# Four graph layers on eight cores: seven places for the adjacency in the first layer and eight in the fourth

## The chip, the cores and the metric

The kernel runs on one Trainium2 chip, on all 8 of its cores. Each core computes one element of the batch, and no core exchanges data with another. The metric is the device time of one execution in microseconds, which is that of the slowest core. Of several runs the median is taken.

## What is computed

For each batch element there is a state x of 1024 nodes by 256 features and an adjacency matrix adj of 1024 by 1024. Four graph layers follow each other; each normalizes x, takes the positive part, and adds its result to x:

```python
h = jnp.maximum(_layernorm(x, axis=-1), 0.0)
x = x + _L0_gnn_ref(h, adj, ...)   # weight = adj * exp(q @ k.T), rows divided by their sum, times value
h = jnp.maximum(_layernorm(x, axis=-1), 0.0)
x = x + _L1_gnn_ref(h, adj, w)     # (adj @ h) @ w
h = jnp.maximum(_layernorm(x, axis=-1), 0.0)
x = x + _L2_gnn_ref(h, adj, W)     # relu of concat(h, adj @ h / deg) @ W.T
h = jnp.maximum(_layernorm(x, axis=-1), 0.0)
x = x + _L3_gnn_ref(h, adj, ...)   # below
```

The fourth layer weighs the adjacency anew and applies the result twice:

```python
e = leaky_relu(sj[:, None, :] + si[:, :, None] + ab[0], negative_slope=0.2)
alpha_matrix = A * jnp.exp(e)
transition = alpha_matrix / (jnp.sum(alpha_matrix, axis=-1, keepdims=True) + 1e-12)
for k in range(3):
    H = H + Xk @ Wk[k] + bk[k]
    Xk = transition @ Xk
return relu(H)
```

## The kernel before

Every matrix product is made of three TensorE passes over operands that are split into a high and a low part (`three`, L931 to L933): high by high, high by low, low by high. ScalarE makes the high part by a cast, VectorE the low part by a subtraction. The order of the work on each engine is written out by hand in strings of step names (`FIRST_PE`, `WEIGHTS_ACT` and so on), and semaphores tie the engines together. The change leaves these strings alone.

The adjacency is stored transposed and is loaded in 16 pieces of 512 KB, each a pair of 128-row blocks by 512 columns. Loads 0 to 7 serve the first layer, loads 8 to 15 bring the same eight pieces again for the fourth. In the first layer a piece is used three times: VectorE multiplies the exponentials by it (`product`, L792), ScalarE casts it into `a_hi` (`adj_hi`, L525) and VectorE subtracts to get `a_lo` (`split_adj`, L806). The split matrix then serves layers two and three. In the fourth layer, for each piece v, ScalarE writes two exponentials into `a_work` (`exp3`, L581), VectorE takes their maximum with a bound and multiplies by the adjacency (`product3`, L817, two instructions a piece), ScalarE casts the pair into `a_hi` (`w_split`, L587), VectorE makes `a_lo` (L825), and TensorE runs the weighed pass `V` v over it (`weighed`, `agg`). The fifth weighed pass, the first of the second half, also waits for all eight copies of a projection (`g1_copy`, L592), which stand between those steps in ScalarE's order.

All adjacency loads go out on SP's queue, which holds SP's other transfers too: x, the weights, the column transfers `si_row` of the fourth layer (L336, L338), and the stores of the result. `adj_in` has two places, so load s goes to place s % 2, and from load 2 on SP waits until that place has been read (`freed`):

```python
if s <= 9:
    sp.wait_ge(mul_done, 2 * (s - 1))
    sp.wait_ge(alo_done, s - 1)
else:
    sp.wait_ge(mul3_done, 2 * (s - 9))
```

Loads 8 and 9 go out when the residual of the first layer is read (`res_read`, L1). Loads 10 to 15 stand behind the two column transfers and each waits for the product over the piece that lay in its place. Memory for the matrices is laid out by hand in a slab of 124 KB for each partition; `x_in`, `adj_in` and the split weights `wm`, `w1`, `w2` and `wk10` lie outside it in room of their own. GpSimd splits the later weights (`split_weights`, L424 and L425) and makes the norms' factors.

The start waits for x on SP's queue and for wq_raw on ScalarE's queue: TensorE's first useful products (L904) need wq_raw.

Of the kernel before, what the change touches and what calls it, by code (L numbers as in the profile page):

```python
# [5 lines left out]
F32 = mybir.dt.float32  # L6
F32R = mybir.dt.float32r
# [69 lines left out]
def gnn_program(nc, x_d, adjT_d, Wq_bq_d, Wk_d, small_d, WvT_d, bv_d, w1_d, w2_d, wv3T_d, wk2_d, wk10_d, bk3_d, out_d):  # L77
    ctx = ExitStack()
    with ctx:
# [7 lines left out]
        base = -(-nc.sbuf_base // 32) * 32  # L87
        sb("slab", [P, 124 * KB // 4])

# [42 lines left out]

        x_in = sb("x_in", [P, NB, D])
        x = at("x", [P, NB, D], F32, 108 * KB)
        r_hi = [sb(f"r{k}_hi", [P, NB, RW], F32R) for k in range(2)]
        r_lo = [sb("r0_lo", [P, NB, D], F32R), at("r1_lo", [P, NB, D], F32R, 116 * KB)]
        adj_in = sb("adj_in", [P, 2, 2, CH])


        wm = [sb(f"wm_{s}", [P, FB, D], F32R) for s in ("hi", "lo")]  # L140
        wv = [sb(f"wv_{s}", [P, FB, RW], F32R) for s in ("hi", "lo")]
        w1 = [sb(f"w1_{s}", [P, FB, D], F32R) for s in ("hi", "lo")]
        w2 = [sb(f"w2_{s}", [P, FB, 2 * D], F32R) for s in ("hi", "lo")]
        wk2 = [sb(f"wk2_{s}", [P, FB, RW], F32R) for s in ("hi", "lo")]
        wk10 = [sb(f"wk10_{s}", [P, FB, 2 * D], F32R) for s in ("hi", "lo")]

# [33 lines left out]
        stored = sem("stored")  # L180
        adj_loaded = [sem("adj_loaded0"), sem("adj_loaded1")]
        warm_set = sem("warm_set")
# [90 lines left out]
        def chunk(c):  # L273
            return slice(c * CH, (c + 1) * CH)

        def halves(w):
            return w.rearrange("(a p) n -> p a n", p=P)
# [8 lines left out]
        def _(sp):  # L286
            def load_adj(s):


                c, pair_of = s % 8 // 4, s % 4  # L290
                src = adjT_d.rearrange("(a m p) n -> a p m n", m=2, p=P)[pair_of][:, :, chunk(c)]
                sp.dma_start(adj_in[:, s % 2], src).then_inc(adj_loaded[s % 2], 16)

            def freed(s):


                if s <= 9:
                    sp.wait_ge(mul_done, 2 * (s - 1))
                    sp.wait_ge(alo_done, s - 1)
                else:  # L300
                    sp.wait_ge(mul3_done, 2 * (s - 9))
# [57 lines left out]
        def _(pool):  # L359
# [91 lines left out]
        def _(act):  # L451
# [62 lines left out]
            def adj_hi(v):  # L514


                mb, n = pair(v)
                act.wait_ge(adj_loaded[v % 2], 16 * (v // 2 + 1))
# [6 lines left out]
                sc.copy(a_hi[:, mb, n], adj_in[:, v % 2]).then_inc(ahi_done, 1)  # L525

# [85 lines left out]
        def _(dve):  # L612
# [168 lines left out]
            def adj_loads(s):  # L781

                dve.wait_ge(adj_loaded[s % 2], 16 * (s // 2 + 1))

            def product(t):

                c, m = divmod(t, NB)
                adj = adj_in[:, t // 2 % 2, t % 2]
# [11 lines left out]
            def split_adj(v):  # L800

                mb, n = pair(v)
                if v == 0:
                    dve.wait_ge(setup_p, SETUP_WV)
                dve.wait_ge(ahi_done, v + 1)
                ve_.tensor_tensor(a_lo[:, mb, n], adj_in[:, v % 2], a_hi[:, mb, n].bitcast(F32),  # L806
                                  ALU.subtract).then_inc(alo_done, 1)

            def product3(v):
# [5 lines left out]
                for m in range(mb.start, mb.stop):  # L815
                    dve.wait_ge(e3_done, 2 * v + m - mb.start + 1)
                    ve_.scalar_tensor_tensor(out=a_work[:, m, n], in0=a_work[:, m, n], scalar=esj[:, m:m + 1],  # L817
                                             in1=adj_in[:, v % 2, m - mb.start], op0=ALU.max,
                                             op1=ALU.mult).then_inc(mul3_done, 1)
# [385 lines left out]
```

## Time and profile before

| | us |
|---|---|
| median of 3 runs | 212.67 |
| lowest and highest of them | 211.29, 214.25 |
| the profiled execution | 210.59 |
| its span on the slowest core (core 5) | 208.8 |
| spans of the eight cores | 204.8 to 208.8 |
| TensorE busy on core 5 | 200.6 |
| VectorE, ScalarE, GpSimd busy on core 5 | 128.8, 98.3, 60.0 |

The profile is of one execution. The span runs from a core's first instruction to its last; 1.79 us of the execution lie outside it. TensorE's busy time holds its pipelined matmuls, whose ends are modelled, so a busy TensorE is not one at its peak.

### The profile page before, as it was taken

What the parts mean: (1) busy time and instruction counts of PE and PEld (TensorE: products, weight loads), DVE (VectorE), ACT (ScalarE), POOL (GpSimd) and SP (SyncE); (2) the same over time, 40 slices, a digit from 0 to 9 for tenths busy, and PEclk for the clock granted to TensorE, in tenths of its full rate; (3) what the DMA queues carried; (4) which work ended last, traced back from release to release, by engine and by line L of the source; (5) the groups of instructions that cost most, each with busy time, mean ns of one, the idle gap of its engine ahead of it and who ended that gap; (6) DMA issues with size and microseconds to landing.
All of it is one profiled execution on the core that took longest, in us unless ns stands there. A gap on an engine that the chain in (4) does not pass through costs nothing.

```text
span 208.8 us, 3621 instructions; the slowest of 8 cores (204.8 to 208.8 us)
## 1 busy us (share of the span) xinstructions
PE 200.6 (96%) x1336; PEld 184.2 (88%) x1336; DVE 128.8 (62%) x317; ACT 98.3 (47%) x215; POOL 60.0 (29%) x113
## 2 busy tenths in 40 slices
PE   7997999999999999999999999999999969999993
PEld 7876889989989988888988899998889969999993
DVE  4394479695878696257752209987487599330832
ACT  2327576475548635125482301479898685030000
POOL 1319600000045207917289004462000000067000
PEclk9999999999999999999999999999999988999999
DMA  5970002333032843200000000000066740000131
GB/s 157 272 166 35 3 0 83 111 93 120 6 104 95 227 153 110 92 0 0 0 3 0 3 0 0 3 2 27 27 161 172 187 137 0 0 3 0 43 110 50
DMA packets 9457, 14.40 MB, mean 69 GB/s; under 512 B 728, under 2 KB 4448, under 8 KB 9440
## 3 DMA queue, kind: packets, MB, share of 16 engines
q1 hardware_dynamic: 8752, 13.64, 22.6%
q10 hardware_dynamic: 688, 0.53, 1.1%
q8 instruction: 11, 0.18, 0.3%
q14 instruction: 6, 0.05, 0.1%
HBM read 13.11 MB, written 1.05 MB: 68 GB/s over the span
## 4 chain that ended last, share of the span: by engine, by line
PE 78%; DMA 9%; DVE 6%; ACT 2%; POOL 2%; issue 1%; ACTq 0%; DVEq 0%; POOLq 0%
PE ps L931 25%; PE ps L933 25%; PE ps L932 25%; DMA adj_in<-adjT_dram 6%; DMA wq_raw<-wq_bq_dram 3%; DVE a_work L817 3%; PE ps L950 2%; POOL rstd L374 1%; DVE ht_lo L672 1%; ACT h L469 1%; PE ps L904 1%; ACT terms L592 1%; ACT a_hi L587 0%; DVE bn L650 0%; POOL nmr L376 0%
## 5 line engine op out<-in xcount | busy, mean ns | idle before, releaser
L931 PE MATMUL ps<-r_hi,a_hi 128*128 128x258 f32 (+1 forms) x192 | 55.5, 289 | 2.0 <-ACT terms L592 1.8
L932 PE MATMUL ps<-r_lo,a_hi 128*128 128x256 f32 x192 | 54.8, 285 | 0.0
L933 PE MATMUL ps<-r_hi,a_lo 128*128 128x258 f32 (+1 forms) x192 | 54.7, 285 | 0.0
L931 PEld LDWEIGHTS ps<-r_hi,a_hi 128*128 128x128 f32 x192 | 36.9, 192 | 2.5 <-ACT terms L592 2.0
L932 PEld LDWEIGHTS ps<-r_lo,a_hi 128*128 128x128 f32 x192 | 37.1, 193 | 0.1
L933 PEld LDWEIGHTS ps<-r_hi,a_lo 128*128 128x128 f32 x192 | 37.0, 193 | 0.0
L372 POOL TENSOR_SCALAR ve<-mv 128x1 f32<-128x1 f32 x24 | 5.2, 218 | 72.5 <-DVE mv L644 71.5
L469 ACT ACTIVATE h<-x,nmr,rstd 128x256 f32<-128x256 f32 x24 | 14.4, 613 | 23.4 <-POOL nmr L376 23.4
L931 PE MATMUL ps<-r_hi,p_hi 128*128 128x258 f32 x64 | 18.0, 282 | 0.0
L933 PE MATMUL ps<-r_hi,p_lo 128*128 128x258 f32 x64 | 18.0, 282 | 0.0
L932 PE MATMUL ps<-r_lo,p_hi 128*128 128x256 f32 x64 | 18.0, 281 | 0.0
L374 POOL TENSOR_TENSOR rstd<-ve,minus_half 128x1 f32<-128x1 f32 x24 | 15.4, 640 | 2.0
L554 ACT ACTIVATE p_work<-ps,g 128x512 f32<-128x512 f32 x16 | 11.0, 688 | 8.9 <-PE ps L933 8.2
L388 POOL TENSOR_TENSOR r_lo<-terms,r_hi 128x256 fp32r<-128x256 f32 x4 | 2.7, 690 | 41.4 <-ACT r_hi L598 41.4
L797 DVE TENSOR_TENSOR p_lo<-p_work,p_hi 128x512 fp32r<-128x512 f32 x16 | 10.9, 689 | 5.9 <-ACT p_hi L560 5.8
L817 DVE SCALAR_TENSOR_TENSOR a_work<-a_work,esj,adj_in 128x512 f32<-128x512 f32 x16 | 11.2, 750 | 5.3 <-DMA adj_in<-adjT_dram 3.8
L792 DVE TENSOR_TENSOR p_work<-p_work,adj_in 128x512 f32<-128x512 f32 x16 | 10.9, 688 | 3.7 <-ACT p_work L554 3.7
L931 PE MATMUL ps<-ht_hi,t_hi 128*128 128x512 f32 x32 | 12.9, 402 | 0.0
L775 DVE SCALAR_TENSOR_TENSOR u<-ps,rden,terms 128x256 f32<-128x256 f32 x8 | 3.9, 482 | 14.4 <-PE ps L933 14.4
L931 PE MATMUL ps<-a_hi,r_hi 128*128 128x512 f32 x32 | 12.7, 397 | 0.0
L933 PE MATMUL ps<-a_hi,r_lo 128*128 128x512 f32 x32 | 12.6, 394 | 0.0
L560 ACT CAST p_hi<-p_work 128x512 fp32r<-128x512 f32 x16 | 9.8, 618 | 6.0 <-DVE p_work L792 6.0
(137 smaller groups left out, 499.8 us busy)
## 6 DMA issues: line engine op xcount, KB each, us to landing
adj_in<-adjT_dram SPq DMA_DIRECT2D x16, 512.0 KB, 4.3
x_in<-x_dram SPq DMA_DIRECT2D x4, 256.0 KB, 6.3
w_raw<-w_dram SPq DMA_DIRECT2D x1, 512.0 KB, 3.9
wk_raw<-wk_dram SPq DMA_DIRECT2D x1, 512.0 KB, 6.3
si<-si_row SPq DMA_DIRECT2D x2, 256.0 KB, 3.4
out_dram<-x SPq DMA_DIRECT2D x1, 512.0 KB, 2.9
bk_raw<-bk_dram SPq DMA_DIRECT2D x1, 384.0 KB, 7.0
wq_raw<-wq_bq_dram ACTq DMA_DIRECT2D x1, 257.0 KB, 6.9
```

The costliest lines, as they stand in the source:

```text
L372: gp.tensor_scalar(ve[:, j:j + 1], mv[:, j, 1:2], LN_EPS, 1.0, ALU.add, ALU.mult).then_inc(ve_done, 1)
L374: gp.tensor_tensor(rstd[:, j:j + 1], ve[:, j:j + 1], minus_half[:], ALU.pow).then_inc(rstd_done, 1)
L469: sc.activation(h[:, (q - 1) % HRING], src[:, j], ACT.Relu, bias=nmr[:, j:j + 1], scale=rstd[:, j:j + 1]).then_inc(h_done, 1)
L554: sc.activation(p_work[:, t % RING], ps[:, S_BANK + t % 2], ACT.Exp, bias=g[:, m:m + 1]).then_inc(exp_done, 1)
L560: sc.copy(p_hi[:, t % RING], p_work[:, t % RING]).then_inc(phi_done, 1)
L792: ve_.tensor_tensor(p_work[:, t % RING], p_work[:, t % RING], adj, ALU.mult).then_inc(mul_done, 1)
L797: ve_.tensor_tensor(p_lo[:, t % RING], p_work[:, t % RING], p_hi[:, t % RING].bitcast(F32), ALU.subtract).then_inc(plo_done, 1)
L817: ve_.scalar_tensor_tensor(out=a_work[:, m, n], in0=a_work[:, m, n], scalar=esj[:, m:m + 1], in1=adj_in[:, v % 2, m - mb.start], op0=ALU.m ...
L931: mm(out, a_hi_, b_hi, start=first, stop=False)
L932: mm(out[:, 0:b_lo.shape[-1]], a_hi_, b_lo, start=False, stop=False)
L933: return mm(out, a_lo_, b_hi, start=False, stop=last)
L950: last = nc.tensor.transpose(ps[:, tr_bank(l, j), blk(fb)], h[:, q % HRING, blk(fb)], ident[:])
```

## The change

The change gives the adjacency more places in memory. The slab grows to 164 KB, and `x_in`, `w1`, `w2`, `wk10` and `wm` move into it beside or on top of the new places. `adj_in` has seven places (124 to 152 KB); places 2 to 6 share their room with `w1`, `w2` and `wk10`, which GpSimd writes after the first layer. In the fourth layer the eight pieces go to places 0 and 1, to two places in the room of `x_in`, to one in the room of `wm`, and to places 2, 3 and 4 once `w1` and `w2` have been used. Each load of a layer has a semaphore of its own.

```diff
-        x_in = sb("x_in", [P, NB, D])
+        adj_in = at("adj_in", [P, 7, 2, CH], F32, 124 * KB)
+        x_in = at("x_in", [P, NB, D], F32, 152 * KB)
+        adj_x = at("adj_x", [P, 2, 2, CH], F32, 152 * KB)
...
-        adj_in = sb("adj_in", [P, 2, 2, CH])
+        adj_m = at("adj_m", [P, 2, CH], F32, 160 * KB)
...
-        wm = [sb(f"wm_{s}", [P, FB, D], F32R) for s in ("hi", "lo")]
+        wm = [at(f"wm_{s}", [P, FB, D], F32R, (160 + 2 * n) * KB) for n, s in enumerate(("hi", "lo"))]
...
+        w1 = [at(f"w1_{s}", [P, FB, D], F32R, (132 + 2 * n) * KB) for n, s in enumerate(("hi", "lo"))]
+        w2 = [at(f"w2_{s}", [P, FB, 2 * D], F32R, (136 + 4 * n) * KB) for n, s in enumerate(("hi", "lo"))]
...
+        wk10 = [at(f"wk10_{s}", [P, FB, 2 * D], F32R, (144 + 4 * n) * KB) for n, s in enumerate(("hi", "lo"))]
...
-        adj_loaded = [sem("adj_loaded0"), sem("adj_loaded1")]
+        adj_loaded = [sem(f"adj_loaded{k}") for k in range(NV)]
...
+        def adj_at(s):
+
+            if s < NV:
+                return adj_in[:, s % 7]
+            return (adj_in[:, 0], adj_in[:, 1], adj_x[:, 0], adj_x[:, 1], adj_m[:],
+                    adj_in[:, 2], adj_in[:, 3], adj_in[:, 4])[s - NV]
...
-                sp.dma_start(adj_in[:, s % 2], src).then_inc(adj_loaded[s % 2], 16)
+                sp.dma_start(adj_at(s), src).then_inc(adj_loaded[s % NV], 16)
...
             def graph():
 
-                for s in range(2, 8):
-                    freed(s)
+                for s in range(2, 7):
                     load_adj(s)
+                sp.wait_ge(mul_done, 2)
+                sp.wait_ge(alo_done, 1)
+                load_adj(7)
                 later_weights()
                 sp.wait_ge(res_read, L1)
-
-                for s in range(8, 10):
-                    freed(s)
+                for s in range(NV, NV + 5):
+                    load_adj(s)
+                sp.wait_ge(res_done, L1 + NB)
+                load_adj(NV + 5)
+                sp.wait_ge(pj_done, 2 * NB)
+                for s in range(NV + 6, 2 * NV):
                     load_adj(s)
                 sp.wait_ge(setup_p, SETUP_P)
                 for c in range(2):
                     si_row(c)
-                for s in range(10, 16):
-                    freed(s)
-                    load_adj(s)
...
                     pool.wait_ge(w_more_loaded, 16 * N_W_MORE)
+                    pool.wait_ge(mul_done, NT)
+                    pool.wait_ge(alo_done, NV)
                     pool.wait_ge(tlo_done, 4)
```

The readers of the adjacency (`product`, `split_adj`, `adj_hi`, `product3`) take their operand from `adj_at` and wait for `adj_loaded` of their piece.

Two places of SP's queue show the new order. First, SP's queue from the first adjacency load to the first load of the later weights; x_in, wv_raw, bv_row and w_raw are inputs, and alo_done and mul_done count VectorE's splits and products. Before:

```order
L292 DMA adj_in<-adjT_dram 128x2x512
L352 DMA wv_raw<-wv3T_dram 128x2x256
L353 DMA bv_row<-bv_dram 128x256
L292 DMA adj_in<-adjT_dram 128x2x512
L292 DMA adj_in<-adjT_dram 128x2x512 [waits alo_done,mul_done] x6
L330 DMA w_raw<-w_dram 128x2x256 [waits s_done]
```

Now:

```order
L301 DMA adj_in<-adjT_dram 128x2x512
L354 DMA wv_raw<-wv3T_dram 128x2x256
L355 DMA bv_row<-bv_dram 128x256
L301 DMA adj_in<-adjT_dram 128x2x512 x6
L301 DMA adj_in<-adjT_dram 128x2x512 [waits alo_done,mul_done]
L332 DMA w_raw<-w_dram 128x2x256 [waits s_done]
```

Five loads that waited now follow load 1 directly; load 7 alone still waits.

Second, SP's queue from the second round of adjacency loads to the first store; the si rows are the column transfers, res_read, res_done and pj_done count work of the layers before, and mul3_done counts the fourth layer's products. Before:

```order
L292 DMA adj_in<-adjT_dram 128x2x512 [waits alo_done,mul_done,res_read]
L292 DMA adj_in<-adjT_dram 128x2x512 [waits alo_done,mul_done]
L336 DMA si_row<-si_rows 4x128 [waits si_read,setup_p]
L338 DMA si_55<-si_row 128x512 [waits si_written]
L336 DMA si_row<-si_rows 4x128 [waits si_read]
L338 DMA si_55<-si_row 128x512 [waits si_written]
L292 DMA adj_in<-adjT_dram 128x2x512 [waits mul3_done] x6
L343 DMA out_dram<-x 128x4x256 [waits out_done]
```

Now:

```order
L301 DMA adj_in<-adjT_dram 128x2x512 [waits res_read]
L301 DMA adj_in<-adjT_dram 128x2x512
L301 DMA adj_x<-adjT_dram 128x2x512 x2
L301 DMA adj_m<-adjT_dram 128x2x512
L301 DMA adj_in<-adjT_dram 128x2x512 [waits res_done]
L301 DMA adj_in<-adjT_dram 128x2x512 [waits pj_done]
L301 DMA adj_in<-adjT_dram 128x2x512
L338 DMA si_row<-si_rows 4x128 [waits si_read,setup_p]
L340 DMA si_55<-si_row 128x512 [waits si_written]
L338 DMA si_row<-si_rows 4x128 [waits si_read]
L340 DMA si_55<-si_row 128x512 [waits si_written]
```

All eight loads of the fourth layer now stand ahead of the column transfers, and none of them waits for a product of that layer.

## Rows read from the trace of the kernel before

**Rows 1.** Spans of the cores: us from first to last instruction, granted clock.
```profile
core 1: 208.1 us, clock 1.000
...
core 5: 208.8 us, clock 0.991
core 6: 206.7 us, clock 1.000
core 7: 204.8 us, clock 1.000
```

**Rows 2.** Chain of waits, core 5, fourth layer: start us, us, what.
```profile
153.44 5.60 DMA adj_in<-adjT_dram
...
160.51 6.01 DMA adj_in<-adjT_dram
```

**Rows 3.** TensorE in order of time, core 5: start, us, line, shape, idle before.
```profile
167.46 0.28 PE L933 MATMUL ps<-r_hi,a_lo 128*128 128x258 f32 x1
169.57 0.39 PE L931 MATMUL ps<-r_hi,a_hi 128*128 128x258 f32 x1 [1.83 <-ACT terms L592]
...
170.92 0.42 PE L932 MATMUL ps<-r_lo,a_hi 128*128 128x256 f32 x1
...
174.15 0.32 PE L932 MATMUL ps<-r_lo,a_hi 128*128 128x256 f32 x1
```

**Rows 4.** Stretch 165 to 175 us: busy time by engine, clock; core 5, then 7.
```profile
165.00:175.00 10.00, 8.16 (x55) 7.96 (x55) 8.17 (x12) 5.37 (x8) 0.00 (x0) 0.83 0.43 123
165.00:175.00 10.00, 10.00 (x84) 9.81 (x83) 9.51 (x15) 7.33 (x12) 0.00 (x0) 1.00 0.31 95
```

**Rows 5.** VectorE in order of time, fourth layer: cores 5, 7 and 1.
```profile
150.67 2.74 DVE L817 SCALAR_TENSOR_TENSOR a_work<-a_work,esj,adj_in 128x512 f32<-128x512 f32 x4 [1.36 <-ACT a_work L581]
...
182.15 0.16 DVE L753 SCALAR_TENSOR_TENSOR den<-esi,ps 128x2 f32<-128x2 f32 x1 [2.97 <-PE ps L933]
...
150.45 2.74 DVE L817 SCALAR_TENSOR_TENSOR a_work<-a_work,esj,adj_in 128x512 f32<-128x512 f32 x4 [1.35 <-ACT a_work L581]
...
178.14 0.16 DVE L753 SCALAR_TENSOR_TENSOR den<-esi,ps 128x2 f32<-128x2 f32 x1 [1.47 <-PE ps L933]
...
152.75 2.74 DVE L817 SCALAR_TENSOR_TENSOR a_work<-a_work,esj,adj_in 128x512 f32<-128x512 f32 x4 [1.36 <-ACT a_work L581]
...
181.43 0.16 DVE L753 SCALAR_TENSOR_TENSOR den<-esi,ps 128x2 f32<-128x2 f32 x1 [1.23 <-PE ps L933]
```

**Rows 6.** In order of time, core 5: third projection's last copy, first column transfer.
```profile
119.66 0.37 ACT L498 COPY terms<-ps 128x256 f32<-128x256 f32 x1 [0.75 <-PE ps L933]
...
143.23 0.34 SPq L336 DMA_DIRECT2D si_row<-si_rows  x1
```

**Rows 7.** Waits of TensorE on core 6: us in total, times, longest.
```profile
PE ps L904 <- DMA wq_raw<-wq_bq_dram: 1.6, 1, 1.6
...
PE ps L931 <- ACT terms L592: 0.2, 1, 0.2
```

**Rows 8.** ScalarE in order of time, core 1, first layer.
```profile
45.65 1.05 ACT L525 CAST a_hi<-adj_in 128x1024 fp32r<-128x1024 f32 x1 [1.67 <-DMA adj_in<-adjT_dram]
```

**Rows 9.** Waits of TensorE on core 1.
```profile
PE ps L931 <- ACT p_work L554: 0.8, 1, 0.8
```

**Rows 10.** SP's queue in order of time, core 5: loads 1 to 7.
```profile
6.72 55.01 SPq L292 DMA_DIRECT2D adj_in<-adjT_dram  x7
```

**Rows 11.** Two early stretches, core 5: last columns clock, DMA share, GB/s.
```profile
8.00:16.00 8.00, 7.17 (x41) 5.70 (x39) 5.84 (x25) 2.08 (x7) 2.05 (x5) 1.00 0.84 213
16.00:30.00 14.00, 13.13 (x78) 11.23 (x79) 8.02 (x20) 9.44 (x21) 8.02 (x12) 1.00 0.03 10
```

**Rows 12.** In order of time, core 5: VectorE in the first layer, GpSimd's first split.
```profile
39.25 0.68 DVE L792 TENSOR_TENSOR p_work<-p_work,adj_in 128x512 f32<-128x512 f32 x1
...
73.77 2.35 DVE L806 TENSOR_TENSOR a_lo<-adj_in,a_hi 128x1024 fp32r<-128x1024 f32 x2
...
83.78 0.61 POOL L424 CAST w_hi<-w_raw 128x512 fp32r<-128x512 f32 x1
```

More of the change, by code:

```diff
@@ L87, in gnn_program @@
         base = -(-nc.sbuf_base // 32) * 32
-        sb("slab", [P, 124 * KB // 4])
+        sb("slab", [P, 164 * KB // 4])
         def at(name, shape, dt, off):
@@ L136, in gnn_program @@
         r_lo = [sb("r0_lo", [P, NB, D], F32R), at("r1_lo", [P, NB, D], F32R, 116 * KB)]
-        adj_in = sb("adj_in", [P, 2, 2, CH])
-        wm = [sb(f"wm_{s}", [P, FB, D], F32R) for s in ("hi", "lo")]
+        adj_m = at("adj_m", [P, 2, CH], F32, 160 * KB)
+        wm = [at(f"wm_{s}", [P, FB, D], F32R, (160 + 2 * n) * KB) for n, s in enumerate(("hi", "lo"))]
         wv = [sb(f"wv_{s}", [P, FB, RW], F32R) for s in ("hi", "lo")]
-        w1 = [sb(f"w1_{s}", [P, FB, D], F32R) for s in ("hi", "lo")]
-        w2 = [sb(f"w2_{s}", [P, FB, 2 * D], F32R) for s in ("hi", "lo")]
+        w1 = [at(f"w1_{s}", [P, FB, D], F32R, (132 + 2 * n) * KB) for n, s in enumerate(("hi", "lo"))]
+        w2 = [at(f"w2_{s}", [P, FB, 2 * D], F32R, (136 + 4 * n) * KB) for n, s in enumerate(("hi", "lo"))]
         wk2 = [sb(f"wk2_{s}", [P, FB, RW], F32R) for s in ("hi", "lo")]
-        wk10 = [sb(f"wk10_{s}", [P, FB, 2 * D], F32R) for s in ("hi", "lo")]
+        wk10 = [at(f"wk10_{s}", [P, FB, 2 * D], F32R, (144 + 4 * n) * KB) for n, s in enumerate(("hi", "lo"))]
         bv_row = sb("bv_row", [P, D])
@@ L291, in load_adj @@
                 src = adjT_d.rearrange("(a m p) n -> a p m n", m=2, p=P)[pair_of][:, :, chunk(c)]
-                sp.dma_start(adj_in[:, s % 2], src).then_inc(adj_loaded[s % 2], 16)
[L294 to L301, printed above, removed]
+                sp.dma_start(adj_at(s), src).then_inc(adj_loaded[s % NV], 16)
             def graph():
-                for s in range(2, 8):
-                    freed(s)
+                for s in range(2, 7):
                     load_adj(s)
+                sp.wait_ge(mul_done, 2)
+                sp.wait_ge(alo_done, 1)
+                load_adj(7)
                 later_weights()
                 sp.wait_ge(res_read, L1)
-                for s in range(8, 10):
-                    freed(s)
+                for s in range(NV, NV + 5):
[4 more added lines that the diff above has]
+                for s in range(NV + 6, 2 * NV):
                     load_adj(s)
@@ L517, in adj_hi @@
                 mb, n = pair(v)
-                act.wait_ge(adj_loaded[v % 2], 16 * (v // 2 + 1))
+                act.wait_ge(adj_loaded[v], 16)
                 if v == 0:
@@ L524, in adj_hi @@
                     act.wait_ge(setup_v, SETUP_V)
-                sc.copy(a_hi[:, mb, n], adj_in[:, v % 2]).then_inc(ahi_done, 1)
+                sc.copy(a_hi[:, mb, n], adj_at(v)).then_inc(ahi_done, 1)
             def t_split(v):
@@ L781, in adj_loads @@
             def adj_loads(s):
-                dve.wait_ge(adj_loaded[s % 2], 16 * (s // 2 + 1))
+                dve.wait_ge(adj_loaded[s % NV], 16 * (s // NV + 1))
             def product(t):
                 c, m = divmod(t, NB)
-                adj = adj_in[:, t // 2 % 2, t % 2]
+                adj = adj_at(t // 2)[:, t % 2]
                 if t % 2 == 0:
@@ L805, in split_adj @@
                 dve.wait_ge(ahi_done, v + 1)
-                ve_.tensor_tensor(a_lo[:, mb, n], adj_in[:, v % 2], a_hi[:, mb, n].bitcast(F32),
+                ve_.tensor_tensor(a_lo[:, mb, n], adj_at(v), a_hi[:, mb, n].bitcast(F32),
                                   ALU.subtract).then_inc(alo_done, 1)
@@ L817, in product3 @@
                     ve_.scalar_tensor_tensor(out=a_work[:, m, n], in0=a_work[:, m, n], scalar=esj[:, m:m + 1],
-                                             in1=adj_in[:, v % 2, m - mb.start], op0=ALU.max,
+                                             in1=adj_at(NV + v)[:, m - mb.start], op0=ALU.max,
                                              op1=ALU.mult).then_inc(mul3_done, 1)
```

## The prediction

> **What bounds the kernel now.** I read four views in this order: spans of the cores, chain of waits, TensorE's rows in order of time, and the same stretch on another core. The spans [rows 1] show that the time is that of the slowest of eight cores that do equal work: core 5 ends at 208.8 us, core 1 at 208.1, core 6 at 206.7, core 7 at 204.8. A gain counts only down to the next slowest core.
>
> On core 5 the chain [rows 2] leaves TensorE in one place alone after the start, in the fourth layer: from a landed pair of adjacency blocks through VectorE's product, back through a freed place, the next load on SP's queue (5.60 and 6.01 us from the product's end to the landing), the next product, ScalarE's split and the copy of a projection queued behind it (L592), and only then TensorE. The reader should see that these are two rounds of the same loop: two places, eight loads, so six of them wait for a product to free a place. TensorE's rows [rows 3] show what comes of it: the matmul that starts at 167.46 has its successor at 169.57, where neighbours stand 0.12 us apart, so 1.99 us are lost (the row itself books 1.83 us idle and names ScalarE's copy). Then 15 matmuls take from 170.92 to 174.15, 0.215 us apiece where 0.119 is usual: 3.23 us for 1.79, another 1.44 us. The granted clock is 0.83 over that stretch of 10 us [rows 4], which is 3.4 us at the lower level of 1.2 GHz and the rest at 2.4; what went before it is the gap.
>
> Core 7 is the control. It runs the same program, and in the same stretch its TensorE is busy 10.00 of 10.00 us at clock 1.00 [rows 4]. From its first adjacency product of the layer to the first denominator after the last weighed pass (150.45 to 178.14) it needs 27.69 us; core 5 needs 31.48 (150.67 to 182.15), core 1 28.68 (152.75 to 181.43) [rows 5]. So core 5 loses 3.79 us, of which 1.99 + 1.44 = 3.43 are named above, and core 1 loses 0.99. Core 7 loses nothing at TensorE, though it too had two places: ScalarE and VectorE can keep pace, and 27.69 us is what TensorE's own work costs there.
>
> **The change part by part.** *Fourth layer.* The six waits for freed places go. Loads 8 to 12 are issued one behind the other once the first layer's residual is read, load 13 after the second layer's output projection, 14 and 15 after the third layer's projection. The last copy behind that projection runs at 119.66 us, and the first of the column transfers that now stand behind these waits on SP's queue left at 143.23 [rows 6]: 23 us of slack, so I price the added waits at nothing. If that cover were gone, the layer's first exponential, which waits for those transfers, would be late one for one. All pairs are then in place before the first product, five of them by far. What is late next? TensorE itself, as on core 7. I take each core's stage down to core 7's 27.69 us: minus 3.8 us on core 5, minus 1.0 on core 1. For core 6 the waits list 0.2 us of TensorE behind the copy [rows 7]; I take minus 0.3. Bounds: 0 (core 7) to 3.8 (core 5) for any one core.
>
> *First layer.* Loads 2 to 6 no longer wait for a product and a split, load 7 only for the first of each. On core 5 nobody waited for an adjacency block here. On core 1 ScalarE did once: 1.67 us before 45.65, for pair 3 [rows 8], and TensorE stood 0.8 us behind an exponential [rows 9]. I take minus 0.8 for core 1 and nothing for the rest; bounds 0 and 1.67.
>
> *The five early loads.* Before, SP issued its second load at 6.72 us and the next six over the 55 us that follow [rows 10]; now five follow within some 2 us. That is 5 x 512 KB = 2.62 MB on top of what is in the queue. The DMA engines ran at 0.84 busy and 213 GB/s from 8 to 16 us, and at 0.03 from 16 to 30 [rows 11]. At 213 GB/s the addition takes 12.3 us and fills that empty stretch, to about 28 us. Pair 2 is first used by the product at 39.25 us [rows 12]. All weights and x that the start waits for were issued on SP's queue before these loads. So the loads are in time and cost nothing by this reckoning. Their possible price is at the start: TensorE waited for wq_raw 1.6 us on core 6 [rows 7], with loads on both queues; a core that lags may now meet a neighbour's longer backlog. Bounds: 0 to three more waits of that size (below, in the last rival); I take 0, since before, too, both queues were full while wq_raw was on its way.
>
> *Weights and x in shared room.* GpSimd's first split of the later weights (83.78 us) gains two waits, for the last product and the last split of the first layer; VectorE's last two splits start at 73.77 and end at 76.1 [rows 12], 7.7 us earlier. Nothing is queued ahead that would change this: cost nothing. The sixteen loads, the engines' instructions and their order stay; only VectorE's and ScalarE's wait targets differ, eight semaphores with one count each in place of two.
>
> *Sum for this execution.* Core 5: 208.8 - 3.8 = 205.0. Core 1: 208.1 - 1.0 - 0.8 = 206.3. Core 6: 206.7 - 0.3 = 206.4. Core 7 stays at 204.8. The slowest is now core 6 or 1, at 206.4: the span shrinks by 2.4 us. The execution as a whole took 210.59 us, 1.79 above its span, so 208.2.
>
> *From there to the median.* The median shown is 212.67, 2.08 above the profiled execution. Of what differs from core to core in it, adjacency waits make up 3.8 us (layer four) and 0.8 (layer one), the start about 1.5 (first products of the layer lie between 150.45 and 152.75, less the 0.8). By that share three quarters of the 2.08, 1.6, might go with the waits; with a start that stays as it is I take 1.3. So 212.67 - 2.4 - 1.3 = 209.0 us, 1.7% down.
>
> **The rivals.** A difference of 2% (4.25 us; below 208.4 or above 216.9) is about what a measurement of this kernel can tell from no change.
>
> *Everything above the profiled execution was adjacency wait.* Then the median of the new kernel stands near this execution's corrected 208.2, and lower where the slowest core starts less late; core 7's 204.8 + 1.79 = 206.6 would be the floor. I take 207.9: faster by 2.2%. For it: one such gap brought 1.99 us and the slow clock behind it 1.44 us more, and a run with two gaps would be some 3.4 us longer, which is near the whole distance from 210.59 to the highest run of 214.25. Against: the trace shows the late starts of cores 1 and 6, which the change doesn't reach.
>
> *The slowest core is slow at its start.* If the median run's slowest core is one like core 6 or 1, late by its first loads and hardly waiting in layer four, then it gains 0.3 to 1.8 us: 212.67 - 1.0 = 211.7, the same within 2%. For it: core 1's first product comes 2.3 us after core 7's, and it is the second slowest core with only 1.0 us lost in layer four. Against: in the one execution shown the slowest core is the one with the long waits.
>
> *The early loads hurt the start: slower.* Place: TensorE's first products, which wait for wq_raw on ScalarE's queue, and the norms, which wait for x. If a core starts some microseconds after its neighbours, these loads now run beside 2.62 MB more from each of them. Price: x, wq_raw and wv_raw, which the start needs one after the other, each late by what wq_raw costs on core 6, 3 x 1.6 = 4.8 us on the slowest core: 209.0 + 4.8 = 213.8. It decides from 3.7 us on, where it eats the whole forecast gain. For it: TensorE's wait for wq_raw on core 6 shows that this load is already late there. Against: on each core's own queues nothing is put ahead of what the start needs.
> The Trainium skill (HBM Reference, Specifications) states that the two cores of a pair share one memory's bandwidth, about 358 GB/s each when both stream, which speaks for this rival; by that figure 2.62 MB would take an estimated 7.3 us, and the row of 213 GB/s, with all eight cores loading, is well below it, so no run here shows whether the neighbour or the queue sets the rate.
>
> That the change doesn't do what it says I give no chance of its own: the new order has the loads without the waits.
>
> **How the numbers follow.** Forecast (208.4 to 211.0) 0.46; everything goes, 207.9: 0.36; slow start, 211.7: 0.12; slower than before, 213.8: 0.06, half of it beyond 2% if several cores meet it. So faster 0.36, same 0.46 + 0.12 + 0.03 = 0.61, slower 0.03. Downward the range takes the first rival and some 0.9 us beyond, as cores 6 and 1 could start as core 7 does: 207.0, still above the floor of 206.6. Upward it reaches the slow start: 211.8.
>
> **What would show it right or wrong.** Right: in the fourth layer VectorE waits for no adjacency load on any core, TensorE is busy 10.00 of 10.00 us at clock 1.00 where core 5 had 8.16, every core needs 27.7 us from first product to first late denominator, and the slowest core is one that started late. The DMA share from 16 to 30 us rises from 0.03 to over 0.5. Wrong: a TensorE wait for wq_raw above 1.6 us or later first products in layer four would speak for the slower rival; a gap still standing before the fifth weighed pass, with ScalarE's copy as releaser, would mean that the adjacency was not what held that copy.

## The result, and the profile after

| | before | changed |
|---|---|---|
| median of 6 executions each | 212.08 us | 208.97 us |
| ratio, 95% interval | | 0.9849 (0.9809 to 0.9888) |
| the same, measured a second time | 212.04 us | 210.80 us |
| ratio, 95% interval | | 0.9889 (0.9820 to 0.9959) |

The first measurement meets the forecast of 209.0 us; the second, on another occasion, is 1.8 us above it. Both lie within 2% of before and inside the forecast range. What separates the two is the subject of half the experiments. The profiled execution of the changed kernel took 211.38 us, more than its median: core 5 in it is a core that started late. The medians are of all executions, while the ratios leave out those more than 1.5% above the fastest of their kernel, such as the profiled one and the few in which one half of the chip ran at a lower clock (226.72 us of the changed kernel, 220.04 us of the kernel "all behind wq" below).

Spans of the cores, us from first to last instruction, and mean granted clock, to be held against [rows 1]:

```profile
core 0: 205.4 us, clock 1.000
core 1: 204.8 us, clock 1.000
core 2: 204.9 us, clock 1.000
core 3: 204.7 us, clock 0.999
core 4: 204.7 us, clock 1.000
core 5: 209.6 us, clock 0.992
core 6: 205.6 us, clock 1.000
core 7: 205.4 us, clock 1.000
```

Seven cores end within 0.9 us of one another, where those of before lay between 204.8 and 208.8. Core 5 ends 4.0 us behind the next. First the stage that the change was expected to mend: VectorE in order of time, core 5 and then core 0, first adjacency product of the fourth layer and first late denominator, as in [rows 5].

```profile
155.51 2.74 DVE L821 SCALAR_TENSOR_TENSOR a_work<-a_work,esj,adj_in 128x512 f32<-128x512 f32 x4 [1.35 <-ACT a_work L585]
161.05 2.74 DVE L821 SCALAR_TENSOR_TENSOR a_work<-a_work,esj,adj_x 128x512 f32<-128x512 f32 x4
...
182.94 0.16 DVE L757 SCALAR_TENSOR_TENSOR den<-esi,ps 128x2 f32<-128x2 f32 x1 [2.04 <-PE ps L937]
...
151.36 2.74 DVE L821 SCALAR_TENSOR_TENSOR a_work<-a_work,esj,adj_in 128x512 f32<-128x512 f32 x4 [1.35 <-ACT a_work L585]
...
178.79 0.16 DVE L757 SCALAR_TENSOR_TENSOR den<-esi,ps 128x2 f32<-128x2 f32 x1 [2.05 <-PE ps L937]
```

182.94 - 155.51 = 27.43 us on core 5 and 178.79 - 151.36 = 27.43 us on core 0; the other six lie within 0.1 us of that. Before, it was 27.7 us on the best core and 31.5 on the worst. VectorE's waits list no adjacency load on any core. So the late core is late before the layer begins, and its stage is as short as the others'. The same three stretches on core 5 and then on core 0 (busy time of the engines, and last the clock, DMA share and GB/s), as in [rows 4, 11]:

```profile
8.00:16.00 8.00, 4.76 (x19) 3.61 (x18) 2.52 (x10) 1.27 (x5) 1.03 (x2) 0.79 0.99 269
16.00:30.00 14.00, 12.35 (x71) 10.17 (x71) 8.04 (x30) 6.80 (x17) 9.06 (x14) 1.00 0.58 185
165.00:175.00 10.00, 10.00 (x87) 10.00 (x86) 9.62 (x14) 9.12 (x14) 0.00 (x0) 1.00 0.01 2
...
8.00:16.00 8.00, 6.87 (x39) 5.62 (x39) 5.69 (x25) 2.14 (x7) 1.49 (x3) 1.00 1.02 275
16.00:30.00 14.00, 12.83 (x77) 10.70 (x76) 7.82 (x24) 9.41 (x20) 8.61 (x14) 1.00 0.64 182
165.00:175.00 10.00, 10.00 (x86) 10.00 (x85) 9.34 (x15) 7.41 (x13) 0.00 (x0) 1.00 0.01 2
```

The third row of each is the stage mended: TensorE busy 10.00 of 10.00 us at clock 1.00 where core 5 had 8.16 at 0.83, and the DMA engines idle where they had been 0.43 busy. The second row shows the early loads in the stretch that was empty. The first row tells the two cores apart: core 5 does 4.76 us of products in 8 us, at clock 0.79. TensorE in order of time at that place, core 5 and core 0:

```profile
11.81 3.52 PE L908 MATMUL ps<-wq_raw,wk_raw 128*128 128x257 f32 x8 [3.24 <-DMA wq_raw<-wq_bq_dram]
...
9.35 2.00 PE L908 MATMUL ps<-wq_raw,wk_raw 128*128 128x257 f32 x8 [0.66 <-DMA wq_raw<-wq_bq_dram]
```

Core 5's first weight product starts 2.46 us later, behind 3.24 us of waiting for wq, and then its eight matmuls take 3.52 us where core 0's take 2.00. From there to the first product of the fourth layer core 5 needs 155.51 - 11.81 = 143.70 us and core 0 151.36 - 9.35 = 142.01: 1.69 us more. On the six other cores this distance is 141.95 to 142.09 us. A clock of 0.79 over the 8 us means some 3.4 us at the lower of the two clock levels, 1.2 GHz, behind the wait, and half of that, 1.7 us, is what a busy engine loses by it. So the 4.15 us between the two cores are 2.46 of late data and 1.69 of clock. SyncE's own queue on core 5, in order of time (the loads 1 to 7, as [rows 10], and the loads of the fourth layer, with the column transfer of [rows 6]):

```profile
7.05 32.03 SPq L301 DMA_DIRECT2D adj_in<-adjT_dram  x7
...
85.16 0.88 SPq L301 DMA_DIRECT2D adj_in<-adjT_dram  x2
...
108.28 17.07 SPq L301 DMA_DIRECT2D adj_in<-adjT_dram  x3
148.07 0.34 SPq L338 DMA_DIRECT2D si_row<-si_rows  x1
```

The last load of adjacency is out by 125.4 us (108.28 + 17.07), 22.7 us before the column transfer: the slack that the forecast priced at nothing is there.

### The profile page after: what moved, and what is told of

Its sections match the earlier page's. It is cut to its first block, busy times and chain, and to the rows that moved or that the text cites. A ratio compares the mean times of both kernels' runs of the same rounds, so it can differ in the third digit from the quotient of the medians.

```text
span 209.6 us, 3615 instructions; the slowest of 8 cores (204.7 to 209.6 us)
## 1 busy us (share of the span) xinstructions
PE 199.8 (95%) x1336; PEld 183.2 (87%) x1336; DVE 128.6 (61%) x317; ACT 98.2 (47%) x215; POOL 60.0 (29%) x113
## 4 chain that ended last, share of the span: by engine, by line
PE 87%; DMA 5%; DVE 3%; POOL 2%; issue 1%; ACT 1%; ACTq 0%; POOLq 0%; DVEq 0%
PE ps L935 28%; PE ps L937 27%; PE ps L936 27%; DMA wq_raw<-wq_bq_dram 5%; PE ps L954 2%; PE ps L908 2%; POOL rstd L376 1%; ACT h L473 1%; POOL nmr L378 0%; DVE bn L654 0%; ACT ht_hi L481 0%; POOL rstd L398 0%; PE ps L920 0%; ACTq L459 0%; DVE u L779 0%
## 5 line engine op out<-in xcount | busy, mean ns | idle before, releaser
L935 PE MATMUL ps<-r_hi,a_hi 128*128 128x258 f32 (+1 forms) x192 | 54.6, 284 | 0.0
L936 PE MATMUL ps<-r_lo,a_hi 128*128 128x256 f32 x192 | 54.0, 281 | 0.0
L937 PE MATMUL ps<-r_hi,a_lo 128*128 128x258 f32 (+1 forms) x192 | 54.0, 281 | 0.0
L936 PEld LDWEIGHTS ps<-r_lo,a_hi 128*128 128x128 f32 x192 | 36.3, 189 | 0.1
L937 PEld LDWEIGHTS ps<-r_hi,a_lo 128*128 128x128 f32 x192 | 36.2, 189 | 0.0
L935 PEld LDWEIGHTS ps<-r_hi,a_hi 128*128 128x128 f32 x192 | 36.1, 188 | 0.1
L936 PE MATMUL ps<-a_lo,r_hi 128*128 128x512 f32 x32 | 12.6, 392 | 0.0
```

The costliest lines, as they stand in the source:

```text
L935: mm(out, a_hi_, b_hi, start=first, stop=False)
L936: mm(out[:, 0:b_lo.shape[-1]], a_hi_, b_lo, start=False, stop=False)
L937: return mm(out, a_lo_, b_hi, start=False, stop=last)
```

## The experiments

Each kernel was timed in five rounds against the kernel before, in three groups on three chips: the first four rows of the table, the next four and the last three. The kernel before had medians of 212.04, 211.87 and 212.94 us in them. Waits, stages and the cores at a low clock are of one profiled execution of each; the last column counts all executions but that of 220.04 us. Where the fourth layer waits as before ("first layer alone", "before + both"), the clock can fall there as well as at the start.

```
                         median   ratio (95% interval)     stage of layer 4  wait for wq   cores at clock   executions with
                         us                                us, eight cores   us, longest   0.992 or lower   such a core
the change, again        210.80   0.9889 (0.9820-0.9959)   27.4              2.3           3                5 of 6
fourth layer alone       210.28   0.9896 (0.9839-0.9954)   27.4              2.7           1                4 of 6
first layer alone        211.61   1.0005 (0.9970-1.0041)   27.4 to 30.6      1.1           0                11 of 12
early loads held         210.60   0.9883 (0.9818-0.9948)   27.4              2.1           1                4 of 6
all behind wq            208.31   0.9839 (0.9808-0.9870)   27.4              1.7           0                0 of 5
four places in layer 4   210.50   0.9948 (0.9921-0.9976)   27.4              2.8           3                11 of 12
more warm-up             208.43   0.9851 (0.9818-0.9884)   27.4              1.0           0                1 of 6
behind wq + warm-up      208.21   0.9839 (0.9810-0.9869)   27.4              0             0                0 of 6
the same, again          208.29   0.9798 (0.9764-0.9832)   27.4              0.6           0                0 of 6
before + both            211.39   0.9940 (0.9905-0.9974)   27.6 to 29.3      0.8           0                4 of 12
fourth layer + both      209.89   0.9861 (0.9828-0.9894)   27.4              0.7           0                0 of 6
```

**The change again.** No edit.

> The changed kernel once more, beside the experiments on the same chip. Main theory (the gain is the fourth layer's waits): 0.985 of before, within 0.004; in the profile 27.4 us on every core from the first product of the fourth layer to the first late denominator. Rival (the five early loads cost the start): TensorE's wait for wq_raw is over 2 us on one core or more, where the kernel before had at most 1.6.

210.80 us. Of its six executions five have a core with a mean clock of 0.992 or lower, and take 210.2 to 212.8 us; the one that has none takes 208.07. In the first measurement the four executions between 207.75 and 209.14 us have none. The ratio is at the edge of the main theory's range, and the rival's sign, a wait over 2 us (2.3), is there too, so this run alone doesn't tell the two apart. In the profile the stage is 27.4 us on every core, so it is not the fourth layer that makes the difference. It is the start. There are eight profiled executions with the change in both layers (the first measurement's, and seven of the table's, without the four that have one part of it or none). In them the 56 cores whose clock is above 0.992 all end 196.1 us after their first weight product starts, to within 0.25 us. Of the eight other cores six take 1.7 us more, and two 2.4 and 3.6.

**The fourth layer alone.** The first layer's loads wait for freed places as before.

```diff
-                for s in range(2, 7):
-                    load_adj(s)
-                sp.wait_ge(mul_done, 2)
-                sp.wait_ge(alo_done, 1)
-                load_adj(7)
+                for s in range(2, 8):
+                    sp.wait_ge(mul_done, 2 * (s - 1))
+                    sp.wait_ge(alo_done, s - 1)
+                    load_adj(s)
```

> The fourth layer's part alone: the memory layout and the late loads are those of the change, loads 2 to 7 wait for a product and a split of the first layer as before. Main theory: 0.986 of before (within 0.004), 27.4 us for the fourth layer's stage on every core, ScalarE waits now and then for a block in the first layer. Rival (early loads cost the start): faster than the whole change by 1 us or more and no wait for wq_raw above 1.6 us.

210.28 us, ratio 0.9896: the whole change's, within the intervals, as the main theory had it. And late starts are here too, without any early load, where the rival expected no wait above 1.6 us. TensorE's first weight product, on core 1 and then core 2:

```profile
11.22 3.24 PE L907 MATMUL ps<-wq_raw,wk_raw 128*128 128x257 f32 x7 [2.57 <-DMA wq_raw<-wq_bq_dram]
...
11.48 2.00 PE L907 MATMUL ps<-wq_raw,wk_raw 128*128 128x257 f32 x8 [2.70 <-DMA wq_raw<-wq_bq_dram]
```

and the stretch that follows, on the same two cores:

```profile
11.00:15.00 4.00, 3.78 (x12) 2.94 (x12) 1.09 (x3) 0.94 (x3) 0.00 (x0) 0.57 0.83 254
...
11.00:15.00 4.00, 3.52 (x24) 3.25 (x24) 1.65 (x5) 1.94 (x6) 0.00 (x0) 1.00 0.92 231
```

(Core 1's row is of the time to 14 us and leaves out the last of its eight matmuls; all eight take 3.66 us.) Two cores wait about equally long, 2.57 and 2.70 us; one falls to the lower level behind it and one stays at 1.00. Core 1's first product of the fourth layer comes at 154.90 us and core 2's at 153.51:

```profile
154.90 2.74 DVE L820 SCALAR_TENSOR_TENSOR a_work<-a_work,esj,adj_in 128x512 f32<-128x512 f32 x4 [1.36 <-ACT a_work L584]
...
153.51 2.74 DVE L820 SCALAR_TENSOR_TENSOR a_work<-a_work,esj,adj_in 128x512 f32<-128x512 f32 x4 [1.35 <-ACT a_work L584]
```

143.68 us from the one place to the other against 142.03: the clock alone costs 1.65 us, which is core 5's 1.69 of above found again. A core is late by as much as its wq; one whose clock falls as well is late by some 1.7 us more, or by the 2.4 and 3.6 us of above.

**The first layer alone.** Two loads of the fourth layer go out early; the other six wait for the product two pieces earlier, as before. The pieces keep their eight rooms; only the waits are those of two places.

```diff
-                for s in range(NV, NV + 5):
-                    load_adj(s)
-                sp.wait_ge(res_done, L1 + NB)
-                load_adj(NV + 5)
-                sp.wait_ge(pj_done, 2 * NB)
-                for s in range(NV + 6, 2 * NV):
+                for s in range(NV, NV + 2):
                     load_adj(s)
...
                     si_row(c)
+                sp.wait_ge(res_done, L1 + NB)
+                sp.wait_ge(pj_done, 2 * NB)
+                for s in range(NV + 2, 2 * NV):
+                    sp.wait_ge(mul3_done, 2 * (s - NV - 1))
+                    load_adj(s)
```

> The first layer's part alone: loads 2 to 7 as in the change, but in the fourth layer two loads early and the other six each behind a product, as before. Main theory: 0.997 to 1.000 of before, fourth layer's stage between 27.7 and 31.5 us from core to core, with TensorE gaps and slow clock on some. Rival (the first layer's waits made up half of the gain): 0.992. Rival (early loads cost the start): 1.005 or more.

211.61 us, ratio 1.0005: no gain that the interval of 0.4% shows, neither from the first layer nor from the new layout of memory. VectorE in the fourth layer on core 0:

```profile
151.49 2.74 DVE L821 SCALAR_TENSOR_TENSOR a_work<-a_work,esj,adj_in 128x512 f32<-128x512 f32 x4 [1.35 <-ACT a_work L585]
...
158.49 2.74 DVE L821 SCALAR_TENSOR_TENSOR a_work<-a_work,esj,adj_x 128x512 f32<-128x512 f32 x4 [1.40 <-DMA adj_x<-adjT_dram]
...
165.44 1.41 DVE L821 SCALAR_TENSOR_TENSOR a_work<-a_work,esj,adj_m 128x512 f32<-128x512 f32 x2 [1.86 <-DMA adj_m<-adjT_dram]
...
173.92 1.42 DVE L821 SCALAR_TENSOR_TENSOR a_work<-a_work,esj,adj_in 128x512 f32<-128x512 f32 x2 [0.89 <-DMA adj_in<-adjT_dram]
...
182.10 0.16 DVE L757 SCALAR_TENSOR_TENSOR den<-esi,ps 128x2 f32<-128x2 f32 x1 [1.24 <-PE ps L937]
```

The waits are back, and the stage is 182.10 - 151.49 = 30.61 us, 3.2 more than with the places. The cause of the fourth layer's loss is thereby shown in both directions: taken away in one kernel, put back in another.

**Early loads held.** The whole change, but loads 2 to 6 wait for ScalarE's first cast of adjacency, past 30 us.

```diff
             def graph():
 
+                sp.wait_ge(ahi_done, 1)
                 for s in range(2, 7):
                     load_adj(s)
```

> The whole change, but loads 2 to 6 are held until ScalarE has cast the first block (some 28 us), so that nothing runs beside the start that did not before. Main theory (the early loads cost nothing): the same time as the whole change within 0.4 us. Rival (they cost the start): 1 to 2 us less than the whole change, and TensorE's longest wait for wq_raw falls to 1.6 us or less.

210.60 us, ratio 0.9883 against the whole change's 0.9889: holding the loads gives nothing back that shows. The intervals, 0.7% to either side, could hide a gain of 1 us, so the profile has to decide. TensorE's first weight product on core 6, and the stretch behind it:

```profile
10.76 3.69 PE L909 MATMUL ps<-wq_raw,wk_raw 128*128 128x257 f32 x8 [2.05 <-DMA wq_raw<-wq_bq_dram]
```

```profile
11.00:15.00 4.00, 4.00 (x15) 3.17 (x15) 1.09 (x3) 1.24 (x5) 0.00 (x0) 0.59 0.98 190
```

The DMA engines are 0.98 busy from 11 to 15 us with none of the five loads issued, and the wait and the slow clock are there; four of the six executions have a core with such a clock. What fills the queue is what the kernel before put there too: loads 0 and 1, wv3 and bv.

**All behind wq.** SyncE issues these, too, only when the first weights, wk and wq, have landed (the small load that the expectation names as a third is not waited for).

```diff
+            sp.wait_ge(qk_loaded, 16 * N_QK)
             load_adj(0)
             sp.dma_start(wv3_raw[:], halves(wv3T_d)).then_inc(wv3_loaded, 16)
             sp.dma_start(bv_row[:], bv_d.partition_broadcast(P)).then_inc(bv_loaded, 16)
             load_adj(1)
```

> The whole change, but SyncE issues no adjacency load, wv3 or bv before the three loads of the first weights (small, wk, wq) have landed. Everything behind that is as in the changed kernel. Theory (the late start is wq's transfer sharing the DMA engines with what SyncE issues behind x: adjacency, wv3, bv): TensorE's wait for wq falls to at most 1.0 us on every core, no core runs at 1.2 GHz between 9 and 20 us, and the ratio falls to 0.975 to 0.983 (207 to 208.5 us). Rival (x's four loads, wk and wv alone fill the engines until wq lands, or wq's latency varies by itself): waits from 0.5 to 3 us as in the changed kernel, clock falls on some core in half of the runs, ratio 0.985 to 0.992. Second rival (adjacency now lands too late for the first layer's casts, first at 32 us): ScalarE waits for adjacency; not expected, since the loads go out by about 11 us.

208.31 us, in the first theory's range; the ratio of 0.9839 lies just outside the ranges of both theories. The longest wait for wq is 1.7 us, not the 1.0 expected; whether x and wv cause what is left, or wq's time varies by itself, was not tried. On core 6, which has that wait, the stretch behind it reads:

```profile
11.00:15.00 4.00, 3.53 (x25) 3.18 (x24) 2.59 (x10) 1.94 (x6) 0.00 (x0) 1.00 0.57 81
```

Clock 1.00, and of the executions that the ratio keeps none has a core at 0.992 or lower. The kernel with four places, next, was timed on the same chip and has the start of the changed kernel and the same stage of the fourth layer: it has such a core in 11 of 12 executions and takes 2.2 us more, with intervals that lie apart. Against the changed kernel's own two ratios, 0.9849 and 0.9889, measured at other times, the intervals overlap.

wq itself, from issue to landing, on the slowest core of the changed kernel and of this one (last the KB and the us to landing):

```profile
wq_raw<-wq_bq_dram ACTq DMA_DIRECT2D x1, 257.0 KB, 10.0
...
wq_raw<-wq_bq_dram ACTq DMA_DIRECT2D x1, 257.0 KB, 8.7
```

The Trainium skill (DMA: Bandwidth & Descriptors, Queues, rings and completion order) says that each DMA engine takes turns among the queues for which it has work, packet by packet. By that rule, what SyncE has queued delays wq on ScalarE's queue although it stands on another. The traces agree as far as they go: wq's longest time to landing is 7.8 to 8.7 us in the five profiled kernels that hold SyncE's loads behind it, and 9.0 to 10.0 us in five of the eight that do not (7.8 to 8.4 in the other three). Each of these is one execution, so it is the count of executions with a fallen clock, and the time, that carry the result.

**Four places in the fourth layer.** Four loads early, four wait for the product four pairs ahead, behind the column transfers. The rooms stay eight here too; only the waits are those of four places.

```diff
-                for s in range(NV, NV + 5):
+                for s in range(NV, NV + 4):
                     load_adj(s)
...
+                for s in range(NV + 4, 2 * NV):
+                    sp.wait_ge(mul3_done, 2 * (s - NV - 3))
+                    load_adj(s)
```

> The whole change in the first layer, but in the fourth only four loads are issued before si, and the other four wait, each for the product four pairs earlier (before: two places). Theory (a load takes about 6 us to land against 3.4 us of products and splits for a pair, so two places are too few and three to four are enough): no wait of VectorE for adjacency, 27.4 to 27.7 us from the first product to the first division on every core, as with eight places, and the ratio of the whole change, 0.985 to 0.992. Rival (si's two broadcasts and the last four loads still collide, so that only having all of adjacency ahead of si helps): one wait of 1 us or more for adjacency on several cores, stage 28 to 30 us, ratio 0.993 to 1.0.

The stage is 27.4 us on all cores and VectorE waits for no load: for the stage, the waits of four places do no harm. The ratio, 0.9948, is in the rival's range, though the rival's wait and its longer stage are not there. What is there is the late start: 11 of the 12 executions have a core at 0.992 or lower, and in the profiled one the slowest core, core 3, starts its first weight product at 11.18 us, behind a wait of 2.8 us, and loses 2.4 us more by its clock. The loads of the start are those of the whole change; why more executions start late here than in its two measurements was not tried.

**More warm-up.** Eight more warm-up products where TensorE waits for wq.

```diff
-FIRST_PE = ("w26 w8 T0 T1 M0 M1 T2
+FIRST_PE = ("w26 w8 T0 T1 w8 M0 M1 T2
```

> The whole change and eight more warm-up products of TensorE (0.17 us each, 1.4 us in all), put between the first two pairs of transposes and the first weight product, where TensorE waits for wq. Theory (what separates 208 from 210.5 us in the runs of the changed kernel is that TensorE's granted clock falls to 1.2 GHz behind that wait, which costs some 2 us on that core): the idle time ahead of the first weight product falls by 1.4 us, no core has a mean clock of 0.992 or lower from the start, runs near 210.5 us go, and the median is 208 to 209 us, ratio 0.978 to 0.986, although a core on which wq is early loses up to 0.8 us. Rival (the late wq itself sets the time and the clock is a bystander): same median as the changed kernel or up to 0.8 us more, ratio 0.987 to 0.994.

208.43 us, ratio 0.9851, the first theory's range. Five of its six executions have no core at 0.992 or lower and take 208.14 to 209.46 us; the sixth has one, and takes 211.46. With the same loads in the same queues, the changed kernel measured again had one in five of six, and the kernel with four places, on this chip, in 11 of 12. wq is hardly earlier here: by an estimate from the spans (a core's end less the 196.1 us of above, and less what a fallen clock took), 15 of the 48 cores start their first weight product at 10.2 us or later. One of these 15 fell to the lower clock; of the 81 cores that started so late in the changed kernel and in those with early loads held and four places, 33 did. So the clock is no bystander of the late wq. In the profiled execution the longest idling ahead of the weight product is 1.0 us. The core that fell in the sixth execution started, by the same estimate, at 11.8 us.

**Both edits.**

> Both edits, the loads held behind wq and the eight warm-up products. If both theories hold: 207 to 208 us, ratio 0.975 to 0.980. If only the clock matters: as the kernel with the warm-up products alone. If only the loads matter: as the kernel with the loads held back, or up to 0.8 us more.

> The whole change with both edits of the start, measured once more beside the two others: 207.7 to 208.6 us, ratio 0.981 to 0.987, TensorE's idle time ahead of the first weight product under 0.5 us on every core.

208.21 us and, measured again, 208.29 us; all twelve executions lie between 207.49 and 208.71 us, and none has a core at 0.992 or lower. Beyond either edit alone that is 0.1 to 0.2 us, no more than can be measured: the 207 to 208 us of two gains that add were missed, as each edit alone already removes nearly all clock falls. The idle time ahead of the first weight product was under 0.5 us on all cores in the first profile, and 0.6 on two in the second. The ratio of 0.9798 in the last group is 0.9839 in the other because the kernel before moved (211.87 and 212.94 us), not this one; whether the gain is 2% stays open by its interval. These two edits give the lowest medians of the study, and no execution above 208.71 us.

**The kernel before, and the fourth layer alone, with both edits of the start.**

> The kernel before with the two edits of the start alone (adjacency, wv3 and bv behind the first weights; eight more warm-up products), and none of the change. Theory (two causes that add: the late start, and the fourth layer's waits, up to 3.8 us on the slowest core): the fourth layer's stage still takes 28 to 31.5 us and sets the slowest core alone, 210 to 211.3 us, ratio 0.990 to 0.997. Rival (the start is most of what the changed kernel gained): ratio 0.980 to 0.986, as with the change.

> The two edits of the start and the change in the fourth layer alone; the first layer's adjacency waits for its two places as before. Theory (the first layer's waits, up to 1.3 us, fall on one or two cores, and show once the start no longer hides them): 208.5 to 209.3 us, ratio 0.985 to 0.989, 0.3 to 1 us above the kernel with both edits and the whole change. Rival (these waits come only with a late start, or are taken up before the second layer): the same as that kernel, 207.7 to 208.4 us.

211.39 and 209.89 us, against 208.29 with the whole change; both ratios lie in the ranges of the first theories, both medians a little above them (the kernel before stood at 212.94 in this group). Taken in this order, the sum splits in three like parts. By the ratios of this group, of some 212.6 us, they are 1.3 us from the start (to 0.9940), 1.7 from the fourth layer (to 0.9861) and 1.3 from the first layer (to 0.9798), each to about 0.7 us by the intervals. The last is what the first-layer part alone had not shown. ScalarE's casts on core 0 of the kernel with the fourth layer alone, as [rows 8]:

```profile
46.17 1.05 ACT L529 CAST a_hi<-adj_in 128x1024 fp32r<-128x1024 f32 x1 [1.71 <-DMA adj_in<-adjT_dram]
```

and TensorE's wait behind it, as [rows 9]:

```profile
PE ps L935 <- ACT p_work L558: 0.8, 1, 0.8
```

These are core 1's two rows of before, 1.67 and 0.8 us, on another core. In time they cost 1.1 us: from its first weight product to the first product of the fourth layer core 0 needs 143.14 us, where core 1 beside it needs 142.06. In the kernel before with both edits the core with the longest wait, core 7, needs 144.31, 2.2 us more. ScalarE waits so on four of the eight cores here and, in the kernel before with both edits, on six, up to 2.8 us; with the whole change on none. That more cores wait when all start alike is in these two executions, but why was not tried.

## Why the prediction was right, and where not

*Fourth layer, minus 3.8 us on the slowest core: right in kind, and in size.* The stage came to 27.43 or 27.44 us on every core, 0.26 under core 7's 27.69, which itself still held a small wait; all that was named as a sign (no wait for adjacency, 10.00 of 10.00 us at clock 1.00, equal stages) is there. Shown by the kernel with the fourth layer alone, and reversed by the one without.

*First layer, minus 0.8 us on core 1: the mechanism right, the size too small, the effect hidden.* On core 1 itself the waits had cost 1.1 us: 143.20 us from the first weight product to the fourth layer, where core 7 needed 142.13. Alone it gave a ratio of 1.0005, since the fourth layer's waits decided the slowest core; on top of the fourth layer it gave nothing beside the late starts (0.9889 and 0.9896). Only with the start mended does it show, as 1.3 us.

*Early loads at no cost: right, as far as the runs tell.* They followed load 1 over some 6 us and not the 2 us of the forecast, but filled the empty stretch as it said. Holding them past 30 us changed neither the time beyond its interval nor the late starts, and the kernel without them has late starts too. The last rival, in which they hurt the start, has thereby nothing left that speaks for it. But the reason that the forecast gave against it, that nothing is put ahead of what the start needs, is weaker than it looks: the kernel with all behind wq points to wq being late by what stands behind x on SyncE's queue. The five loads come on top of DMA engines that are busy without them (0.98).

The Trainium skill's rule on it (HBM Reference, Specifications: two cores share one memory's bandwidth) stays open: core 0 moved 275 GB/s from 8 to 16 us while its neighbour loaded too, more than the 213 of before, and no run here separates the neighbour from the core's own queue. But the sign named for that rival was a poor one. The wait for wq above 1.6 us (3.24) and the later first product (155.51) both appeared, and come as well with nothing queued but what the kernel before had there (2.7 us in the kernel with the fourth layer alone, 2.1 with the early loads held). A sign that can show without the change tells nothing of the change.

*Shared room and later waits at no cost: right.* 22.7 us of slack stood before the column transfer.

*The sum for the execution, 208.2 us, and the start "that stays as it is": the step that missed.* The sum passed over core 3, with 207.1 us the third slowest; its stage took 29.37 us, so the same reckoning puts it at 205.4 and the sum stands. Seven cores ended at 205.6 us or earlier, below the 206.4 of the sum. Core 5 ended at 209.6. The forecast had taken the start's spread as 1.5 us from one execution of before, where the longest wait for wq was 1.6 us and no core's clock fell behind it. It measured 5.0 us (first products of the fourth layer at 150.56 to 155.51): 3.3 of late data (first weight products at 8.55 to 11.81) and 1.7 of slow clock. That term was mis-sized; and the fall of the clock at the start was not in the sum, though the same fall in the fourth layer was.

*From there to the median, minus 1.3 us: met once and not twice.* No row stands behind the step from 1.6 to 1.3 us, which was taken for a start that stays as it is. 208.97 us has few late starts in it, 210.80 has many. The mechanism behind the forecast holds; that its number was met to 0.03 us was luck with the start. The rival by which everything above the profiled execution goes, 207.9 us, is nearly what the changed kernel takes with the start mended (208.2 to 208.3): what it lacked was not adjacency. The rival of the slow start, 211.7 us, was too high, but named the right place.

## What to carry to other kernels

Where the time is that of the slowest of several cores, two delays on different cores hide one another: remove each with the other gone before calling either worthless, as the first layer's part shows (0 us alone, 1.3 us last). A chain of load, product, freed place and next load is cut by a few more places than two, and dead room of weights can hold them; the waits of four places were enough for this stage. A load that the start waits for can be late, and behind the wait TensorE lost another 1.7 to 3.6 us by its clock on some cores here. Holding back the later loads of another engine's queue, or giving TensorE something to do in the wait, took all but one of these falls away from the changed kernel; either alone took the kernel to some 208.4 us.

## What was not expected of the hardware

- Of two cores that waited 2.57 and 2.70 us in one execution, TensorE fell to 1.2 GHz on one and stayed at 2.4 on the other. The granted clock was 0.57 and 1.00 in the stretch from 11 to 15 us, and the fall cost 1.65 us. What else decides was not found.
- wq, the same 257 KB on the same queue, took from 6.8 us (cores 3 and 4) to 10.0 us (core 5) to land in one execution of the changed kernel, issued at 1.7 us on all of them.
